# The third norm and the pool table, moved into the attention block by fifths of the nodes

### What is the reference?

```python
h = jnp.maximum(_layernorm(x, axis=-1), 0.0)
x = x + _L2_gnn_ref(h, src, dst, ...)      # attention: softmax-weighted sum of hc[src] per dst
h = jnp.maximum(_layernorm(x, axis=-1), 0.0)
x = x + _L3_gnn_ref(h, edge_weight1, src, dst, ...)

# _L3_gnn_ref
h = jax.nn.relu(feat @ W_pool.T + b_pool)  # the pool table
m = h[src] * weight
neigh = jax.ops.segment_max(m, dst, num_segments=n)
return feat @ W_self.T + b_self + (neigh @ W_neigh.T + b_neigh)
```

### What does the change do?

`normalize` and `pool_table` are gone. In the attention block, after each fifth's sums, VectorE computes that fifth's mean and scale; ScalarE takes the root, makes the five blocks of `h`, copies their transposes to `hT` (VectorE did that before) and applies the ReLU straight from PSUM; TensorE transposes and multiplies, and adds the bias by a matmul of one row (VectorE added it before). The weights and the list of edge weights are loaded at the start of the attention block and turned there, with ScalarE's copies in place of VectorE's. PSUM tiles are shared, and several small tiles of the pass, the raw weights and the output rows lie in tiles that are free at that time.

```diff
+                    for k, name in enumerate(names):
+                        sp.dma_start(raw[:, k, :, :], a[f"L3_gnn_W_{name}"].rearrange("(k p) n -> p k n", p=P)
+                                     ).then_inc(loads, 16)
+                    sp.dma_start(bias[:], a["L3_gnn_b_pool"].rearrange("(o d) -> o d", o=1)).then_inc(loads, 16)
+                    sp.wait_ge(blank, 1)
+                    for tile, flat in lists:
+                        sp.dma_start(tile, flat).then_inc(listed, 16)
...
+                    for b in range(NB):
+                        sp.wait_ge(relued, b + 1)
+                        sp.dma_start(self.source_table[b * NT:(b + 1) * NT, :], out[:, b, :]).then_inc(stores, 16)
+                    sp.wait_ge(listed, 16 * len(lists))
+                    sp.wait_ge(stores, 16 * NB)
...
                 def _(pool):
+                    nc.gpsimd.memset(self.lane_weight[:], 0.0).then_inc(blank, 1)
...
                 def _(act):
...
+                    for q in range(5):
+                        of = slice(q * fifth, (q + 1) * fifth)
+                        act.wait_ge(steps_made, c0 + of.stop + 2 * q + 1)
+                        nc.scalar.activation(sd[:, of], sd[:, of], ACT.Sqrt).then_inc(root, 1)
+                        act.wait_ge(rstd, r0 + q + 1)
+                        for b in range(of.start, of.stop):
+                            nc.scalar.activation(self.h[:, b, :], self.x[:, b, :], ACT.Relu, scale=rs[:, b:b + 1],
+                                                 bias=nm[:, b:b + 1]).then_inc(made, 1)
+                        for b in range(of.start, of.stop + 1):
+                            if b < of.stop:
+                                act.wait_ge(turned, n0 + b + 1)
+                                nc.scalar.copy(self.hT[:, :, b * NT:(b + 1) * NT], ps_first[b % 2][:, :, 0:NT]
+                                               ).then_inc(kept, 1)
+                            if b > of.start:
+                                act.wait_ge(tabled, b)
+                                nc.scalar.activation(out[:, b - 1, :], ps_table[(b - 1) % 2], ACT.Relu).then_inc(relued, 1)
...
                 def _(pe):
...
+                    def turn(b):
+                        pe.wait_ge(made, n0 + b + 1)
+                        if b >= 2:
+                            pe.wait_ge(kept, n0 + b - 1)
+                        for k in range(2):
+                            last = nc.tensor.transpose(ps_first[b % 2][:, k, 0:NT], self.h[:, b, k * P:(k + 1) * P],
+                                                       self.ident[0:NT, 0:NT])
+                        last.then_inc(turned, 1)
+
+                    def table(b):
+                        pe.wait_ge(kept, n0 + b + 1)
+                        if b >= 2:
+                            pe.wait_ge(relued, b - 1)
+                        for k in range(2):
+                            nc.tensor.matmul(ps_table[b % 2], self.hT[:, k, b * NT:(b + 1) * NT], self.wT["pool"][:, k, :],
+                                             start=k == 0, stop=False)
+                        nc.tensor.matmul(ps_table[b % 2], self.ones[0:1, 0:NT], bias[:], start=False, stop=True
+                                         ).then_inc(tabled, 1)
+                    for q in range(5):
+                        turn(q * fifth)
+                        for b in range(q * fifth, (q + 1) * fifth):
+                            if b + 1 < (q + 1) * fifth:
+                                turn(b + 1)
+                            table(b)
...
                 def _(dve):
...
+                    def variances(q):
+                        of = slice(q * fifth, (q + 1) * fifth)
+                        dve.wait_ge(self.stats_made, n0 + of.stop)
+                        for b in range(of.start, of.stop):
+                            nc.vector.bn_aggr(mv[:, b, :], self.stats[:, b, :]).then_inc(steps_made, 1)
+                        dve.wait_ge(steps_made, c0 + of.stop + 2 * q)
+                        nc.vector.tensor_scalar(sd[:, of], mv[:, of, 1], EPS, None, ALU.add).then_inc(steps_made, 1)
+
+                    def scales(q):
+                        of = slice(q * fifth, (q + 1) * fifth)
+                        dve.wait_ge(root, r0 + q + 1)
+                        nc.vector.reciprocal(rs[:, of], sd[:, of]).then_inc(steps_made, 1)
+                        dve.wait_ge(steps_made, c0 + of.stop + 2 * q + 2)
+                        nc.vector.scalar_tensor_tensor(out=nm[:, of], in0=mv[:, of, 0], scalar=-1.0, in1=rs[:, of],
+                                                       op0=ALU.mult, op1=ALU.mult).then_inc(rstd, 1)
+                    for q in range(5):
+                        sums_in(q)
+                        variances(q)
+                        scales(q)
...
-        k.normalize("norm3")
-        k.pool_table()
```

More of the change, by code:

```diff
@@ L550, in tile_stats @@
         self.nc.vector.bn_stats(self.stats[:, b, :], self.x[:, b, :]).then_inc(self.stats_made, 1)
[L552 to L601, removed]
@@ L1716, in attention_pass @@
         fifth = NB // 5
+        loads, w_turned, w_kept, tabled, relued, stores, blank, listed = (sem(f"pool_{k}") for k in (
+            "loads", "turned", "kept", "made", "relued", "stores", "cleared", "listed"))
+        self.pool_kept = w_kept
+        names = ("pool", "self", "neigh")
+        self.wT = {k: self.sb(f"w_{k}T", [P, 2, D]) for k in names}
+        self.lane_weight = self.sb("lane_weight", [P, LANE])
+        lists = self.by_lanes(self.lane_weight, a["edge_weight1"].rearrange("e o -> (e o)"))
+        steps_made, root, rstd, made, turned, kept = self.norm_events
+        c0, r0, n0 = self.norm_steps, self.norm_parts, self.norm_blocks
+        self.norm_steps, self.norm_parts, self.norm_blocks = c0 + NB + 10, r0 + 5, n0 + NB
         states = nc.dram_tensor("att_states", [P * LANE + P, AS], F32).ap()
@@ L1747, in attention_pass @@
             share = self.sb("att_share", [H, 2, P], ctx=ctx)
[L1748 to L1751, removed]
+            spare = self.h_lanes[:].rearrange("p b d -> p (b d)")[:, LANE * H + 6 * D:NB * D]
+            shares_all = spare[0:HS, 0:2 * H * P].rearrange("p (k h n) -> p k h n", k=2, h=H)
+            ends = spare[0:HS, 2 * H * P:3 * H * P].rearrange("p (h n) -> p h n", h=H)
+            sums = spare[0:HS, 3 * H * P:4 * H * P + 1]
+            first, whole = (spare[:, 4 * H * P + 1 + k * AS:4 * H * P + 1 + (k + 1) * AS] for k in range(2))
             before = self.sb("att_before", [P, 3, H], ctx=ctx)
-            whole = self.sb("att_whole", [P, AS], ctx=ctx)
             inv = self.sb("att_inv", [NT, 2, fifth, H], ctx=ctx)
             neigh = self.aggT[:].rearrange("p a n -> p (a n)")[:, 0:NB * AS].rearrange("p (b d) -> p b d", d=AS)
-            ps_exps = [self.ps(f"att_ps_exps{k}", [P, H * (BATCH + 1)], ctx) for k in range(2)]
+            raw = self.h_lanes[:].rearrange("p b d -> p (b d)")[:, LANE * H:LANE * H + 6 * D].rearrange(
+                "p (w k n) -> p w k n", w=3, k=2)
+            bias = self.sb("pool_bias", [1, D], ctx=ctx)
+            out = rows[0:NT, :, :].rearrange("p t d -> p (t d)")[:, 0:NB * D].rearrange("p (b d) -> p b d", d=D)
+            mv = self.sb("norm3_mv", [NT, NB, 2], ctx=ctx)
+            sd, rs, nm = (self.sb(f"norm3_{k}", [NT, NB], ctx=ctx) for k in ("sd", "rs", "nm"))
+            ps_first = [self.ps(f"att_ps_exps{k}", [P, 2, P], ctx) for k in range(2)]
+            ps_wide = self.ps("att_ps_share", [P, 2, H, P], ctx)
+            ps_table = [ps_wide[0:NT, k, 0:2, :].rearrange("p h n -> p (h n)") for k in range(2)]
             ps_upto = self.ps("att_ps_upto", [H, P], ctx)
             ps_before = self.ps("att_ps_before", [P, H], ctx)
-            ps_share = self.ps("att_ps_share", [HS, 2, H, P], ctx)
+            ps_share = ps_wide[0:HS, :, :, :]
             ps_ends = self.ps("att_ps_ends", [HS, H, P], ctx)
@@ L1773, in exps @@
             def exps(k):
-                return ps_exps[k % 2][:, 0:H * (BATCHES[k][1] + 1)]
+                return ps_first[k % 2].rearrange("p k n -> p (k n)")[:, 0:H * (BATCHES[k][1] + 1)]
             final, (t_final, n_final) = len(BATCHES) - 1, BATCHES[-1]
@@ L1803, in _ @@
                     pool.wait_ge(spares_out, 16)
-                    nc.gpsimd.indirect_dma_start(first[:], None, states, bass.IndirectOffsetOnAxis(
+                    nc.gpsimd.indirect_dma_start(first, None, states, bass.IndirectOffsetOnAxis(
                         ap=self.lane_first[:, 0:1], axis=0)).then_inc(first_in, 16)
@@ L1807, in _ @@
                     nc.gpsimd.indirect_dma_start(states, bass.IndirectOffsetOnAxis(
-                        ap=self.lane_first[:, 0:1], axis=0), whole[:], None).then_inc(fix_out, 16)
+                        ap=self.lane_first[:, 0:1], axis=0), whole, None).then_inc(fix_out, 16)
                     pool.wait_ge(fix_out, 16)
@@ L1818, in _ @@
```

(68 more changed lines are left out.)

### What does the profiler show before the change?

The page is one execution under the profiler, slowest core; times in us unless marked ns, Lnnn a source line. Parts: engine busy times, 40 slices in busy tenths (PEclk is TensorE's granted clock), DMA queues, the critical chain, the costliest instruction groups (busy, mean ns, idle before and its releaser), DMA issues. The chain is left out here.

```text
span 2830.4 us, 19840 instructions
## 1 busy us (share of the span) xinstructions
PE 1161.3 (41%) x4862; PEld 836.8 (30%) x4862; DVE 1427.4 (50%) x3661; ACT 452.4 (16%) x920; POOL 1469.4 (52%) x1472
## 2 busy tenths in 40 slices
PE   5467667676757429999800000000024111111104
PEld 4366656565624215555600000000013000000003
DVE  4156566565799934222154676567653333333341
ACT  3011111111101011111100000000022332222231
POOL 3566666666343330100176766676243777777743
PEclk9788889888956559999955555555556555555557
DMA  4567666666587730000055665566323665555543
GB/s 126 155 189 203 193 188 196 194 196 183 164 274 254 252 121 16 13 11 8 18 158 157 206 195 184 172 200 204 135 60 122 210 199 190 181 180 181 183 158 99
DMA packets 210401, 447.75 MB, mean 158 GB/s; under 512 B 46661, under 2 KB 119226, under 8 KB 210287
## 3 DMA queue, kind: packets, MB, share of 16 engines
q1 hardware_dynamic: 140345, 260.41, 26.5%
q0 software_dynamic: 69136, 185.22, 24.5%
q10 hardware_dynamic: 806, 0.87, 0.1%
HBM read 276.43 MB, written 169.68 MB: 158 GB/s over the span
## 5 line engine op out<-in xcount | busy, mean ns | idle before, releaser
L711 POOL DMA_INDIRECT msg_rows<-message_source_table,msg_index x416 | 401.2, 964 | 244.3 <-issue 117.8
L2123 POOL DMA_INDIRECT best_rows<-message_source_table,lane_source x416 | 431.0, 1036 | 167.5 <-issue 125.6
L1797 POOL DMA_INDIRECT att_rows<-att_table,lane_source x416 | 405.2, 974 | 183.7 <-issue 124.4
L2234 DVE SCALAR_TENSOR_TENSOR best_state<-best_state,lane_line,best_ps_rows 128x256 f32<-128x256 f32 x416 | 199.8, 480 | 381.7 <-DVE best_state L2234 191.0
L841 PE MATMUL msg_ps_sum<-msg_by_edge,msg_rows 128*128 128x128 f32 x1664 | 254.1, 313 | 189.9 <-DVE aggT L771 145.7
L841 PEld LDWEIGHTS msg_ps_sum<-msg_by_edge,msg_rows 128*128 128x128 f32 x1664 | 238.1, 224 | 218.8 <-issue 216.6
L1916 DVE SCALAR_TENSOR_TENSOR aggT<-aggT,lane_carry,att_rows 128x260 f32<-128x260 f32 x388 | 190.8, 492 | 150.1 <-DVE aggT L1916 68.1
L1829 PE MATMUL att_ps_upto<-ident,att_largest 128*4 128x128 f32 x1 | 0.4, 373 | 636.5 <-DVE att_largest L1894 636.5
L771 DVE TENSOR_TENSOR aggT<-aggT,msg_ps_sum 128x256 f32 x416 | 172.7, 415 | 153.3 <-remote 117.5
L2148 ACT ACTIVATE best_ps_rows<-best_rows,lane_weight 128x256 f32<-128x256 f32 x416 | 179.2, 466 | 416.9 <-DVE best_state L2234 279.1
L2182 PE MATMUL best_ps_self<-w_selfT,hT 128*125 128x256 f32 x100 | 51.7, 671 | 466.0 <-remote 369.7
(11 more groups left out here) (317 smaller groups left out, 2103.8 us busy)
## 6 DMA issues: line engine op xcount, KB each, us to landing
att_states<-aggT SPq DMA_DIRECT2D x104, 528.0 KB
msg_window<-message_window_table SPq DMA_DIRECT2D x416, 128.0 KB
best_states<-best_state SPq DMA_DIRECT2D x104, 512.0 KB
attr_states<-attr_work SPq DMA_DIRECT2D x26, 768.0 KB
attr_states<-aggT SPq DMA_DIRECT2D x26, 768.0 KB
attr_work<-in_edge_attr SPq DMA_DIRECT2D x36, 384.0 KB
msg_line<-place_line SPq DMA_DIRECT2D x52, 256.0 KB
msg_rows<-message_source_table,msg_index POOLq DMA_INDIRECT x416
```

The lines of the kernel that those rows point to most:

```text
L711: nc.gpsimd.indirect_dma_start(rows[:, s, t, :], None, table, bass.IndirectOffsetOnAxis(ap=index[:, s, t:t + 1], axis=0)).then_inc(self.ro ...
L1797: nc.gpsimd.indirect_dma_start(rows[:, t % ring, :], None, self.attention_table, bass.IndirectOffsetOnAxis(ap=self.lane_source[:, t:t + 1] ...
L2123: nc.gpsimd.indirect_dma_start(rows[:, g % SLOTS, t, :], None, table, bass.IndirectOffsetOnAxis(ap=self.lane_source[:, g * TG + t:g * TG + ...
L2234: nc.vector.scalar_tensor_tensor(out=state[:, g % STATE_BUFS, t, :], in0=before, scalar=self.lane_line[:, n:n + 1], in1=weighed_row(n), op ...
```

### How long did it take before?

| what | before |
| --- | --- |
| time, median of 3 (lowest to highest) | 2820.5 us (2816.94 to 2825.72) |
| profiled execution, its time | 2832.03 us |
| its span | 2830.4 us |
| TensorE busy in the span | 1161.3 us, 41% |
| VectorE busy | 1427.4 us, 50% |
| ScalarE busy | 452.4 us, 16% |
| GpSimd busy | 1469.4 us, 52% |
| 25 gathers of the nodes' last edges, first and last start | 2064.4 and 2098.4 us |
| first work of the norm block | 2108.36 us |
| first load of the pool block | 2124.86 us |
| first and last table store issued | 2137.5 and 2159.4 us |

### What happened to the run time?

Run time went up by 0.56%.

The change made the kernel slower. Its median is 2838.01 us (2820.51 to 2845.24, 17 runs) against 2819.66 us for the kernel before (2813.38 to 2832.24, 17 runs); the ratio is 1.0056, 95% interval 1.0039 to 1.0072, that is 11 to 20 us; the medians themselves lie 18.35 us apart. The profiled execution of the changed kernel has a span of 2846.4 us, 16.0 us more than before.

A forecast was written before the change was run, and what follows sets the result against it. A serial chain per fifth (ScalarE, then TensorE) bounds: five fifths of 14 us from 2078 end near 2148, a tail of 5 to 9 puts the gather near 2155, 13 us earlier; 2808 us, 2797 to 2820 in 8 of 10 cases.

The forecast's parts named there:

- What bounds and what lies on the path: Last sums to max pass's first gather: all on the path; serial chain per fifth bounds, about twice the gathers' 7.3 us.
- The start and the costs in front: Norm and table start when the first fifth's statistics end, at 2077.22; attention pass's start pays perhaps 0.5 us.
- The cost of a block at each clock: TensorE's six passes and two transposes per node block of the table: 1.6 us at full clock, 3.4 at half.
- The clock: TensorE in each fifth's table: 5 us at half clock, then full; 9 to 10 us for five blocks, 14 a fifth.
- The rival that was named: TensorE at half clock throughout, 4.5 + 17 us a fifth, about 2843 us; slower by over 0.3% had chance 0.12.
- The tail: From the table's end to the max pass's first gather: 5 to 9 us instead of 9.2, with stores further apart.

### Why was the prediction wrong?

In this part "the stretch" is the time from the first fifth's division to the first gather of the max pass: 95.6 us in the kernel before, 112.5 in the changed one.

**What bounds and what lies on the path: right.** The prediction said that everything between the last sums and the first gather of the max pass is on the path, and that the chain per fifth, not the arrival of gathers, would bound. The fifths came 20.58 us apart while their rows arrived every 7.3, and the stretch accounts for the whole change in time.

**The start and the costs in front: right.** The first ReLU of `h` was expected behind the statistics, near 2078, and came at 2077.13. The memset and loads at the start of the attention pass were put at 0.5 us and cost nothing that shows: from the last copy of the attention table's rows to the first of the 416 row gathers pass 8.21 us, before 8.22, and these gathers start over 587.4 us, before over 587.7.

**The cost of a block at each clock: right at half, low at full.** 3.4 us was expected at half clock and 3.46 measured. At full clock it said 1.6; with spare transposes to hold the clock up, a block took 1.86 us. It had priced the two passes of the bias, a one-row pair, like any other two, and the two transposes at 0.1 to 0.2 us each by an estimate. At half clock the pair holds TensorE 1.14 us and a pair of 128 rows 0.85, at full clock 0.62 and 0.43, so the pair explains 0.16 us of the 0.26 that a block at full clock was over; the rest lies with the transposes and the other passes.

**The clock: this is the step that failed.** The prediction said that within each fifth the clock would be at half for 5 us and then rise, so 9 to 10 us for five blocks and, with 4.5 us of ScalarE's work ahead of them, 14 us for a fifth. It carried the rise over from stretches of the kernel before in which every pass had 125 or 128 rows. The changed kernel's table has a one-row pass for the bias in each block, and it begins at half clock. In that state the clock did not rise at all: five blocks took 16.7 us, and with 3.9 us ahead of them a fifth took 20.58.

That is the main cause of the loss. With the bias pass widened to 128 rows, 127 of them zeros, the clock was at full in a part of every fifth, a fifth took 13.8 us in the mean, and the kernel took 2795.24 us against 2812.90 for the kernel before on the same chip (ratio 0.9942): a gain of 17 us in the stretch, where the changed kernel lost 17. The mechanism is narrower than "one-row passes slow the clock". In the kernel before, with a one-row pass added to its table, twelve transposes and four table passes had the clock up first, and it stayed at 1.00 through 25 blocks with one-row passes; that cost 12 us, where the table at half clock throughout had been put at 45 or more. And with the changed kernel's TensorE pauses filled with spare transposes, the clock held in the last four fifths, and the time was 2803.79 us against 2814.19. In the first fifth of that run it fell, behind a pause of 1.13 us with one-row passes on either side, and then stayed at half. So in this table the one-row passes kept a half clock from rising; a full one they did not bring down as long as TensorE made no pause. Why a one-row pass does this stays open: it has few rows, and weight loading stands idle for 0.65 us ahead of it, and no run separates the two.

**The rival that was named: it happened.** The prediction gave half clock throughout as the strongest way to end slower, with 2843 us; measured were 2838.01. It tied this to no cause, though the one-row passes were in the diff. Pauses between fifths, the other candidate, are not needed for it: with all 25 blocks in one batch TensorE worked 85 us without a break at 0.50, and the kernel took 2856.13 us against 2812.90. Nor do they alone suffice: with the bias pass of 128 rows, or with no bias pass, they were there and the clock came up.

**The tail: direction right, size below its range.** 5 to 9 us were expected from the last ReLU of the table to the first gather; it took 3.67, where it had been 9.15 before. So the stretch's 16.9 us are the table's end 22.3 us later, counted from the first fifth's division, less 5.5 us of a shorter tail.

The Trainium skill, "TensorE: Matmul & The Clock Gate", section "What's actually happening", says that half clock is the default and that activity releases it; the levels 0.50 and 1.00 agree, but TensorE busy for 85 us at 0.50 shows that a busy engine alone did not release it here.

### What carries over to other kernels?

When work moves to where TensorE has been idle, its price is that of half clock until a row shows the clock rise (3.46 us a block here, against 1.86 at full), and the rise must be read from a stretch with the same kind of passes. A bias added by a pass of one row is not a free rider. Give the pass all 128 rows, with zeros, or leave the sum to VectorE as the kernel before did (in the attention block no run tried that), and look at the granted clock. Taking apart a well-packed batch for overlap pays only if the engine that then bounds keeps its speed; here the same overlap was worth 17 us or cost 17 us by that alone.

### What did the runs show that was not expected?

- A one-row pass takes longer than one of 128 rows at the same clock: 1.14 against 0.85 us for a pair at half, 0.62 against 0.43 at full. In the changed kernel weight loading stands idle for 0.65 us ahead of each one-row pair. The Trainium skill, "TensorE: Matmul & The Clock Gate", section "Why this matters for your kernels", has a single matmul of 32 rows as long as one of 128; no run here had 32 rows, and at one row it is not so.
- The clock fell near 2078 in the run with spare transposes, behind a pause of only 1.13 us. Elsewhere, in the kernel with 128-row bias passes, it was still at 1.00 in a window, 2070 to 2078, that contains a pause of 4.3 us, and was down only in the next (0.58 in 2078 to 2083).
- One-row passes do not always stop the rise. In the kernel before, the update stage has two of them to eight passes of 128 rows, and there the clock did come up. Four times that mix began at half clock, at 805.45, 847.95, 889.17 and 932.16 us (2.07 us for four passes), and the clock was up 4.5, 9.6, 9.4 and 3.7 us later. So in two of four cases the trace of before already held a slower rise beside one-row passes than the 5 us that the prediction used. The timeline of the kernel before, around the second of these rises:

```profile
854.66 1.91 PE L1035 MATMUL upd_ps<-upd_w,aggT 128*125 128x256 f32 x4
856.51 1.07 PE L1037 MATMUL upd_ps<-upd_b_upd,ones 1*125 1x256 f32 x2
857.51 1.13 PE L1035 MATMUL upd_ps<-upd_w,hT 128*125 128x256 f32 x4
```

How few rows, and how many such passes among the others, it takes to hold the clock down was not measured and stays open.
